# Window attention block: the last group's write to DRAM in front of group 6's reads, output stores behind all reads, and the order of two evictions and one attention changed

## The chip, the cores and the metric

The kernel runs on 1 core of a Trainium2 chip, in float32. The metric is the device time of one execution in microseconds; the time of a kernel is the median of its runs.

## The reference, cut to what matters

The input x is 32 images of 64 channels, 16 x 16 pixels. Five residual steps follow one another:

```
x = x + dwconv3x3(x) * s + b                      # per channel
x = x + W2 relu(W1 x)                             # 64 -> 128 -> 64 channels, scale and bias folded in
x = x + windowed_attention(x)                     # 7 x 7 windows, 4 heads of 16 channels
x = x + dwconv3x3(x) * s + b
x = x + W2 relu(W1 x)
```

The attention is linear: q and k are made positive, cubed and rescaled per token to their old norm, kv = sum over the window of k v, y = q kv / (q sum(k)), then a 5 x 5 convolution of v inside each window is added and the result goes through a projection.

## The kernel before

The images are worked on in 8 groups (NG) of four. Each group goes through two stages: m = 0 to 7 is the first convolution and feed-forward of group m, m = 8 to 15 the second of group m - 8. Between them lies the attention of the group. A convolution needs the image rows with channels and row shifts on the partitions, so three reads from DRAM (L303, 240, 256 and 240 KB, one for each row shift) fill a buffer xc, of which there are NB = 4. For the second stage the result of the attention, x3 (two buffers), is first written to a DRAM tensor mid (L322, 256 KB) and read back in the rows' layout.

Each engine has its instructions in an order written out by hand, and waits for semaphores that count finished results; an engine that waits holds up all that stands behind it.

- **SyncE** (lines 314 to 329) issues, for group c: from c = 5 on an output store of group c - 5 (L315), then the wait for x3 of group c, its write, the wait until the write has landed (mid_out), the wait until the xc buffer is free (conv_ps), and the three reads. Behind the loop stand the stores of groups 3 to 7. The last half group is stored by ScalarE (L613).
- **TensorE** works in steps n. Step n has the convolution, feed-forward and projections of several groups: conv(m) (L646), ffn1 (L668), ffn2 (L674), query (L716), kv_full (L731), kv_rest (L744), key_value_full and key_value_rest (L793, L801), q_norms (L757, L761), attend (L820, L827: q times kv of one group), window_conv (L848, L857: the 5 x 5 convolution of v, in six chunks, two of them in step 5 and three in step 9), turn_y (L770, L774: y transposed) and project (L883). After step 10 a list without a loop follows (L968 to L997). attend(6, 11) waits for y of group 5 (y_ready, L813), as it writes the same PSUM banks. The last group's second stage is cut into two halves (conv(15) with js = 0:1 and 1:2).
- **ScalarE** (L535 to L613) evicts from PSUM: first (L421, convolution), hidden (L428, one activation for each half of the hidden layer), take_v_full, take_v_rest, take_q_norms (L478), take_fm (L507 or L511, the chunks of the window convolution), take_yt (L518, y transposed); it also squares k and q (k_square, k_sixth L456, q_square, q_sixth). In step 5 take_fm(0) stands in front of k_sixth and hidden, in step 9 take_yt(3) behind take_q_norms(7). query in step 5 waits for take_fm(1) (L713).
- **VectorE** makes y (take_y, L1144 to L1158), the last x3 of groups 4 to 7 (third, L1123 to L1130), the evictions of the second stage (second, L1113) and half of the late hidden layers (L1109). **GpSimd** cubes k (L355) and q, adds the window convolution to y (L374, L376) and makes x3 of groups 0 to 3.

Of the kernel before, what the change touches and what calls it, by code (L numbers as in the profile page):

```python
# [15 lines left out]
NG = 8  # L16
GP = 2
# [118 lines left out]
def window_block_kernel(nc, x, taps_in, weights, consts, tables, out):  # L136
# [9 lines left out]
    def by_channel(t):  # L146
        return t.rearrange("(g j a) c h w -> g (a c) j (h w)", j=GP, a=2)

    with ExitStack() as ctx:
# [26 lines left out]
        def ww(name, p=128):  # L176
# [57 lines left out]
        conv_ps, x1_ready, h_ps, f_ps, x2_ready = (sem("conv_ps"), sem("x1_ready"), sem("h_ps"), sem("f_ps"),  # L234
                                                   sem("x2_ready"))
# [58 lines left out]
        @block.sync  # L294
        def _(eng):
            def rows(src, m):

                b, g = m % NB, m % NG
                dst = xc[:, b].rearrange("p k n -> p k n")
                for dy in (1, 0, 2):  # L300
                    to = slice(max(0, 1 - dy) * HW, PX - max(0, dy - 1) * HW)
                    of = slice(max(0, dy - 1) * HW, PX - max(0, 1 - dy) * HW)
                    eng.dma_start(dst[32 * dy:32 * dy + 32, :, to], by_row(src)[:, 8 * g:8 * g + 8, of]).then_inc(xc_in[b], 16)  # L303

            rows(x, 0)
            eng.dma_start(wts[:, :], weights).then_inc(w_in, 16)
            rows(x, 1)
            eng.dma_start(tab[:, :], tables).then_inc(t_in, 16)
            rows(x, 2)
            rows(x, 3)  # L310
            for m in range(NB, NG):
                eng.wait_ge(conv_ps, m - NB + 1)
                rows(x, m)
            def store(c, js):
                eng.dma_start(by_channel(out)[c][:, js], flat(x2[:, c]).rearrange("p (j n) -> p j n", j=GP)[:, js]).then_inc(stored, 16)  # L315

            for c in range(NG):
                if c >= 5:
                    eng.wait_ge(x2_ready, NG + c - 4)
                    store(c - 5, slice(0, GP))  # L320
                eng.wait_ge(x3_ready, c + 1)
                eng.dma_start(by_channel(mid)[c], x3[:, c % 2, :].rearrange("p (j n) -> p j n", j=GP)).then_inc(mid_out, 16)  # L322
                eng.wait_ge(mid_out, 16 * (c + 1))
                eng.wait_ge(conv_ps, NG + c - NB + 1)
                rows(mid, NG + c)
            for c in range(3, NG):
                eng.wait_ge(x2_ready, NG + c + 1)
                store(c, slice(0, GP if c < NG - 1 else 1))
            eng.wait_ge(stored, 16 * (NG + 1))
# [80 lines left out]
        def _(eng):  # L410
# [12 lines left out]
            def hidden(m):  # L423
                for a in range(2 if m < 12 else 1):
                    eng.wait_ge(h_ps, 2 * m + a + 1)
                    if m >= 2 and a == 0:
                        eng.wait_ge(f_ps, m - 1)
                    eng.activation(hid[:, m % 2, a, :], bank(hidden_bank(m) + a), ACT.Relu, bias=ww(f"fb1_{m // NG}")).then_inc(h_ready[a], 1)  # L428
# [70 lines left out]
            def take_fm(e):  # L499
                half, part = FM_CHUNKS[e]  # L500
                eng.wait_ge(fm_ps, e + 1)
                gs = slice(4 * half, 4 * half + 4)
                if part < 2:
                    for wx in range(2):
                        src = bank(P_B + wx).rearrange("p (d s h) -> p s d h", d=8, h=NH)
                        dst = fm[:, wx, gs, :, 32 * part:32 * part + 32].rearrange("p g s (d h) -> p (g s) d h", h=NH)
                        last = eng.activation(dst, src, ACT.Copy)  # L507
                else:
                    src = bank(spare(5 + 4 * half)).rearrange("p (d s h) -> p s d h", d=HD, h=NH)
                    dst = fmr[:, gs].rearrange("p g s (d h) -> p (g s) d h", h=NH)  # L510
                    last = eng.activation(dst, src, ACT.Copy)  # L511
                last.then_inc(fm_ready, 1)

            def take_yt(c):
                eng.wait_ge(yt_ps, c + 1)
                if c >= 2:
                    eng.wait_ge(pj_ps, c - 1)
                eng.activation(yt[:, c % 2, :], bank(P_B), ACT.Copy).then_inc(yt_ready, 1)  # L518
# [35 lines left out]
            for n in range(5, 12):  # L554
                m = conv_of(n)
                if n - 2 < NG:
                    k_square(n - 2)
                if n == 5:
                    take_fm(FM_REST_SLOT[n])
                if m is not None and n > 5:  # L560
                    first(m)
                if 7 <= n < 11:
                    take_projected(n - 7)
                if n - 2 < NG:
                    k_sixth(n - 2)
                if m is not None:
                    hidden(m)
                if n in FM_SLOT:
                    take_fm(FM_SLOT[n])
                if n - 2 < NG:  # L570
                    q_sixth(n - 2)
                if n - 2 < NG + 1:
                    root(n - 2)
                if m is not None and m < NG:
                    second(m)
                if n == 9:
                    take_fm(FM_REST_SLOT[n])
                if n - 2 < NG:
                    take_q_norms(n - 2)
                if n - 1 < NG:  # L580
                    take_v_rest(n - 1)
                if n == 9:
                    take_yt(n - 6)
                    take_fm(FM_LAST)
                if n >= 6 and n != 9:
                    take_yt(n - 6)
                if n - 1 < NG:
                    take_v_full(n - 1)
                    q_square(n - 1)
# [27 lines left out]
        def _(eng):  # L617
# [102 lines left out]
            def kv_full(g, n):  # L720
                eng.wait_ge(x2_ready, g + 1)
                if g >= 1:
                    eng.wait_ge(kfull_ready, g)
                    eng.wait_ge(v_ready, g)
                if 0 <= n - 5:
                    eng.wait_ge(y_ready, n - 4)
                for j in range(GP):
                    for wy in range(2):
                        for a, wx in QUADRANTS:
                            at = place(wy, wx)  # L730
                            last = eng.matmul(bank(P_A + a)[64 * wx:64 * wx + 64, 128 * (2 * j + wy):128 * (2 * j + wy) + 128],  # L731
                                              x2[64 * a:64 * a + 64, g, j, at:at + 64], wkv[64 * a:64 * a + 64], start=True, stop=True)
                last.then_inc(full_ps, 1)
# [191 lines left out]
            for n in range(5, 11):  # L925
                m = conv_of(n)
                if n == 5:
                    ffn1(m, n)
                    attend(n - 5, n)
                    key_value_full(n - 3, n)  # L930
                    window_conv(FM_REST_SLOT[n], n)
                else:
                    if m is not None:
                        conv(m, n)
                    if n - 3 < NG:
                        key_value_full(n - 3, n)
                    if n >= 7:
                        project(n - 7, n)
                    if m is not None:
                        ffn1(m, n)  # L940
                    attend(n - 5, n)
                if n in FM_SLOT:
                    window_conv(FM_SLOT[n], n)
                    if m is not None:
                        ffn2(m)
                    if n - 1 < NG:
                        query(n - 1, n)
                else:
                    if n - 1 < NG:
                        query(n - 1, n)  # L950
                    if m is not None:
                        ffn2(m)
                if n == 9:
                    window_conv(FM_REST_SLOT[n], n)
                    turn_y(n - 6, n)
                if n - 1 < NG:
                    kv_rest(n - 1, n)
                if n - 3 < NG:
                    key_value_rest(n - 3)
                if n - 2 < NG:  # L960
                    q_norms(n - 2)
                if n == 9:
                    window_conv(FM_LAST, n)
                elif n >= 6:
                    turn_y(n - 6, n)
                if n - 1 < NG:
                    kv_full(n - 1, n)
            conv(10, 11)  # L968
            attend(6, 11)
            project(4, 11)  # L970
            ffn1(10, 11)
            turn_y(5, 11)
# [382 lines left out]
```

## Time and profile before

| what | value |
|---|---|
| median of 2 timed runs | 179.88 us (179.56 to 180.2) |
| profiled execution, its own time | 180.93 us |
| its span, first to last instruction | 177.8 us |
| mean granted TensorE clock | 0.978 |
| TensorE busy | 158.7 us (89%) |
| VectorE, ScalarE, GpSimd busy | 103.7, 83.7, 57.5 us |
| DMA | 18.77 MB, 106 GB/s on the mean |

The profile is of one execution. Times in its rows are microseconds from the start of its span; some 3.1 us of its own time lie outside the span. PE is TensorE, DVE VectorE, ACT ScalarE, POOL GpSimd, SP SyncE, and SPq SyncE's queue, which issues DMAs; the time of a row of SPq is that of the issue, not of the transfer. The granted clock is a share of TensorE's full speed of 2.4 GHz.

### The profile page before, as it was taken

The numbers are of one execution on the slowest core, as the hardware profiler recorded it, in microseconds if no ns is written. First come the engines' busy times: TensorE is split into PE (matmuls) and PEld (weight loads), VectorE is DVE, ScalarE is ACT, GpSimd is POOL, SyncE is SP. The second block draws the span as 40 slices with busy tenths as digits, with TensorE's granted clock in tenths as the row PEclk, the third lists the DMA queues.
The fourth block names the chain that finished last, engine by engine and source line by source line (L and its number), as shares of the span: only waits on it lengthen the run. The fifth ranks groups of instructions, "written<-read, shape, count | busy, mean of one in ns | idle before, by whom it ended". The sixth has DMA issues, their size and how long they took to land.

```text
span 177.8 us, 6668 instructions
## 1 busy us (share of the span) xinstructions
PE 158.7 (89%) x2840; PEld 77.7 (44%) x2840; DVE 103.7 (58%) x270; ACT 83.7 (47%) x178; POOL 57.5 (32%) x75
## 2 busy tenths in 40 slices
PE   6987999899898799999996799979999999795694
PEld 3322242627274664583383554764354343131331
DVE  1157363958687498598587785941468857060033
ACT  2036769494936565755745427623424051141122
POOL 3000018261817303364926908800723230000000
PEclk9999999999999999999999969999999999999789
DMA  6999999900000000000153180270161296696603
GB/s 148 293 260 269 216 215 208 215 17 6 0 4 4 4 4 4 0 4 4 56 126 58 65 173 4 77 159 4 54 157 23 69 271 143 182 259 143 209 0 118
DMA packets 18028, 18.77 MB, mean 106 GB/s; under 512 B 1104, under 2 KB 17744, under 8 KB 17872
## 3 DMA queue, kind: packets, MB, share of 16 engines
q1 hardware_dynamic: 17568, 17.83, 42.7%
q10 hardware_dynamic: 432, 0.52, 1.2%
q8 instruction: 22, 0.36, 0.9%
q14 instruction: 6, 0.05, 0.1%
HBM read 14.16 MB, written 4.19 MB: 103 GB/s over the span
## 4 chain that ended last, share of the span: by engine, by line
PE 56%; DMA 8%; ACT 5%; DVE 4%; issue 4%; SPq 2%; POOL 1%; ACTq 0%; DVEq 0%; POOLq 0%
PE ps L646 12%; PE ps L668 6%; PE ps L674 5%; DMA mid<-x 5%; PE ps L731 4%; PE ps L770 3%; PE ps L757 3%; PE ps L883 3%; PE ps L716 3%; DMA xc<-mid 3%; PE ps L820 2%; PE ps L801 2%; PE ps L857 2%; PE ps L827 2%; PE ps L848 2%
## 5 line engine op out<-in xcount | busy, mean ns | idle before, releaser
L646 PE MATMUL ps<-xc,dwf 96*32 96x480 f32 (+3 forms) x408 | 43.7, 563 | 6.1 <-DMA xc<-mid 5.1
L368 POOL TENSOR_TENSOR qt<-q 128x512 f32<-128x512 f32 x8 | 10.7, 1337 | 59.3 <-ACT q L462 59.3
L646 PEld LDWEIGHTS ps<-xc,dwf 96*32 96x32 f32 x408 | 12.2, 111 | 34.4 <-issue 24.2
L421 ACT ACTIVATE x<-ps,wts 128x512 f32<-128x512 f32 x15 | 10.3, 685 | 22.0 <-PE ps L646 22.0
L668 PE MATMUL ps<-x,w1s 64*128 64x512 f32 x60 | 17.6, 670 | 2.9 <-DVE kvm L1104 1.4
L428 ACT ACTIVATE hid<-ps,wts 128x512 f32<-128x512 f32 x27 | 17.2, 683 | 5.3 <-PE ps L668 5.3
L674 PE MATMUL ps<-hid,w2s 128*64 128x512 f32 x60 | 17.7, 614 | 0.9 <-ACT hid L428 0.9
L1058 DVE TENSOR_REDUCE nrm<-k 128x10 f32<-128x640 f32 x8 | 6.6, 820 | 14.2 <-ACT k L456 14.2
L355 POOL TENSOR_TENSOR k<-k 128x640 f32<-128x640 f32 x8 | 12.4, 1548 | 3.4 <-ACT k L450 3.4
L374 POOL TENSOR_TENSOR y<-y,fm 128x512 f32<-128x512 f32 x8 | 10.2, 1272 | 10.0 <-DVE y L1158 6.9
L1109 DVE TENSOR_SCALAR hid<-ps,wts 128x512 f32<-128x512 f32 x3 | 2.3, 751 | 16.1 <-PE ps L668 16.0
L731 PE MATMUL ps<-wts,x 64*64 64x128 f32 x256 | 11.2, 294 | 0.3 <-DVE y L1158 0.3
L757 PEld LDWEIGHTS ps<-cst,q 64*64 64x64 f32 x512 | 10.8, 134 | 1.5 <-ACT q L470 0.9
L757 PE MATMUL ps<-cst,q 64*64 64x1 f32 x512 | 10.1, 192 | 0.3 <-ACT q L470 0.3
L731 PEld LDWEIGHTS ps<-wts,x 64*64 64x64 f32 x256 | 8.7, 143 | 3.2 <-issue 3.2
L361 POOL TENSOR_TENSOR vm<-vrest,cst 128x640 f32<-128x640 f32 x8 | 10.1, 1263 | 0.0
L716 PE MATMUL ps<-x,wts 64*64 64x512 f32 x32 | 8.6, 612 | 1.4 <-DVE kvm L1091 1.4
L668 PEld LDWEIGHTS ps<-x,w1s 64*128 64x128 f32 x60 | 4.8, 193 | 11.3 <-issue 6.3
L620 PE MATMUL ps<-x 128*128 128x512 f32 x12 | 7.8, 818 | 1.5 <-DVE x L1161 1.5
L1091 DVE TENSOR_TENSOR kvm<-ps,cst 128x544 f32<-128x544 f32 x8 | 5.7, 716 | 5.0 <-PE ps L793 5.0
L1104 DVE TENSOR_TENSOR kvm<-ps,cst 128x680 f32<-128x680 f32 x8 | 6.9, 861 | 2.8 <-issue 2.0
L433 ACT ACTIVATE vfull<-ps,cst 128x512 f32<-128x512 f32 x8 | 5.5, 687 | 6.3 <-DVE kraw L1022 6.3
(139 smaller groups left out, 278.3 us busy)
## 6 DMA issues: line engine op xcount, KB each, us to landing
xc<-in_x SPq DMA_DIRECT2D x16, 240.0 KB, 10.9
xc<-mid SPq DMA_DIRECT2D x16, 240.0 KB, 4.3
xc<-in_x SPq DMA_DIRECT2D x8, 256.0 KB, 10.1
mid<-x SPq DMA_DIRECT2D x8, 256.0 KB, 2.6
xc<-mid SPq DMA_DIRECT2D x8, 256.0 KB, 3.4
out<-x SPq DMA_DIRECT2D x7, 256.0 KB, 4.6
tab<-in_tables SPq DMA_DIRECT2D x1, 1024.0 KB, 11.6
wts<-in_weights SPq DMA_DIRECT2D x1, 644.0 KB, 7.6
```

The lines of the kernel that those rows point to most:

```text
L355: eng.tensor_tensor(k3[:, :], k2[:, :], k1[:, :], ALU.mult).then_inc(k3_ready, 1)
L361: eng.tensor_tensor(vm[:, g % 2, :, :, 0:C], vrest[:, g].unsqueeze(2).broadcast_to([128, 2, 5, C]), cc("mask5").unsqueeze(1).unsqueeze(3). ...
L368: eng.tensor_tensor(qt[:, g % QB, 0:GC], q2[:, g % 2, 0:GC], q1[:, :], ALU.mult).then_inc(qt_ready, 1)
L374: eng.tensor_tensor(full, full, fm[:, :, c].rearrange("p x s c -> p x (s c)"), ALU.add)
L421: eng.activation(x1[:, m % 2, :], bank(m % 2), ACT.Identity, bias=ww(f"dwb_{m // NG}")).then_inc(x1_ready, 1)
L428: eng.activation(hid[:, m % 2, a, :], bank(hidden_bank(m) + a), ACT.Relu, bias=ww(f"fb1_{m // NG}")).then_inc(h_ready[a], 1)
L646: last = eng.matmul(out_ps[32 * q:32 * q + 32, :, :, to], dwf[:, s, q % 2, i, :], src[:, :, :, of], start=(i == 0), stop=False, skip_group ...
L668: eng.matmul(bank(hidden_bank(m) + a), w1s[p, s, :], x1[p, m % 2, :], start=True, stop=True).then_inc(h_ps, 1)
L674: last = eng.matmul(bank(m % 2)[64 * a:64 * a + 64], w2s[:, s, :], hid[:, m % 2, a, :], start=False, stop=True, skip_group_check=True)
L716: last = eng.matmul(bank(P_B + 1)[p].rearrange("p (j n) -> p j n", j=GP), ww("wq")[p], x2[p, g, :, 0:PX], start=True, stop=True)
L731: last = eng.matmul(bank(P_A + a)[64 * wx:64 * wx + 64, 128 * (2 * j + wy):128 * (2 * j + wy) + 128], x2[64 * a:64 * a + 64, g, j, at:at + ...
L757: eng.matmul(bank(P_H + a)[64 * h:64 * h + 64, at:at + 1], src[p, of:of + 64], one[p], start=True, stop=True)
```

## The change

SyncE: no output store is issued inside the loop any more. The write of group 7 is issued inside the turn of group 6, behind the waits for group 6's write and buffer, in front of group 6's reads; the turn of group 7 has only its wait and its reads. All eight stores stand behind the loop. ScalarE: in step 5 take_fm(0) moves behind k_sixth and hidden; in step 9 take_yt(3) moves in front of take_q_norms(7). TensorE: attend(6, 11) moves in front of conv(10, 11). No instruction and no transfer is added or removed.

```diff
@@ -314,16 +314,19 @@
             def store(c, js):
                 eng.dma_start(by_channel(out)[c][:, js], flat(x2[:, c]).rearrange("p (j n) -> p j n", j=GP)[:, js]).then_inc(stored, 16)
 
-            for c in range(NG):
-                if c >= 5:
-                    eng.wait_ge(x2_ready, NG + c - 4)
-                    store(c - 5, slice(0, GP))
+            def write(c):
                 eng.wait_ge(x3_ready, c + 1)
                 eng.dma_start(by_channel(mid)[c], x3[:, c % 2, :].rearrange("p (j n) -> p j n", j=GP)).then_inc(mid_out, 16)
+
+            for c in range(NG):
+                if c < NG - 1:
+                    write(c)
                 eng.wait_ge(mid_out, 16 * (c + 1))
                 eng.wait_ge(conv_ps, NG + c - NB + 1)
+                if c == NG - 2:
+                    write(NG - 1)
                 rows(mid, NG + c)
-            for c in range(3, NG):
+            for c in range(NG):
                 eng.wait_ge(x2_ready, NG + c + 1)
                 store(c, slice(0, GP if c < NG - 1 else 1))
             eng.wait_ge(stored, 16 * (NG + 1))
@@ -555,8 +558,6 @@
                 m = conv_of(n)
                 if n - 2 < NG:
                     k_square(n - 2)
-                if n == 5:
-                    take_fm(FM_REST_SLOT[n])
                 if m is not None and n > 5:
                     first(m)
                 if 7 <= n < 11:
@@ -565,6 +566,8 @@
                     k_sixth(n - 2)
                 if m is not None:
                     hidden(m)
+                if n == 5:
+                    take_fm(FM_REST_SLOT[n])
                 if n in FM_SLOT:
                     take_fm(FM_SLOT[n])
                 if n - 2 < NG:
@@ -575,12 +578,12 @@
                     second(m)
                 if n == 9:
                     take_fm(FM_REST_SLOT[n])
+                    take_yt(n - 6)
                 if n - 2 < NG:
                     take_q_norms(n - 2)
                 if n - 1 < NG:
                     take_v_rest(n - 1)
                 if n == 9:
-                    take_yt(n - 6)
                     take_fm(FM_LAST)
                 if n >= 6 and n != 9:
                     take_yt(n - 6)
@@ -965,8 +968,8 @@
                     turn_y(n - 6, n)
                 if n - 1 < NG:
                     kv_full(n - 1, n)
+            attend(6, 11)
             conv(10, 11)
-            attend(6, 11)
             project(4, 11)
             ffn1(10, 11)
             turn_y(5, 11)
```

## Rows read from the trace of the kernel before

**Rows 1.** Timeline of SyncE's queue, 85 to 178 us: start, us, line, transfer, count
```profile
138.49 0.38 SPq L322 DMA_DIRECT2D mid<-x  x1
...
141.07 1.33 SPq L303 DMA_DIRECT2D xc<-mid  x3
...
144.75 0.38 SPq L322 DMA_DIRECT2D mid<-x  x1
...
147.47 1.31 SPq L303 DMA_DIRECT2D xc<-mid  x3
...
148.82 0.45 SPq L315 DMA_DIRECT2D out<-x  x1
...
162.05 13.31 SPq L315 DMA_DIRECT2D out<-x  x5
```

**Rows 2.** Chain that ended last, 147 to 178 us: start, us, what
```profile
149.31 4.83 DMA mid<-x
...
156.28 4.40 DMA mid<-x
...
161.56 4.48 DMA xc<-mid
...
166.08 2.13 PE ps L646 x24
...
170.22 1.38 PE ps L646 x24
...
175.17 0.47 ACT x L611
```

**Rows 3.** Busy time by stretch: engines, then granted clock, DMA share, GB/s
```profile
161.00:165.00 4.00, 1.26 (x16) 0.15 (x4) 0.00 (x0) 0.69 (x1) 0.00 (x0) 1.00 0.84 188
...
165.00:167.50 2.50, 1.42 (x20) 0.85 (x24) 0.00 (x0) 0.00 (x0) 0.00 (x0) 0.84 0.98 316
...
166.85:170.15 3.30, 3.30 (x21) 0.86 (x13) 0.00 (x0) 0.47 (x1) 0.00 (x0) 0.51 0.14 48
```

**Rows 4.** Timeline of the tail: start, us, engine, line, count, idle before, releaser
```profile
147.57 0.25 DVE L1130 SCALAR_TENSOR_TENSOR x<-ps,projc,x 128x28 f32<-128x28 f32 x1
...
150.47 0.26 DVE L1130 SCALAR_TENSOR_TENSOR x<-ps,projc,x 128x28 f32<-128x28 f32 x1
...
152.96 2.68 PE L646 MATMUL ps<-xc,dwf 96*32 96x512 f32 x24 [1.31 <-DMA xc<-mid]
...
159.58 2.68 PE L646 MATMUL ps<-xc,dwf 96*32 96x512 f32 x24
```

**Rows 5.** Timeline of step 5
```profile
56.48 1.55 POOL L355 TENSOR_TENSOR k<-k 128x640 f32<-128x640 f32 x1 [0.73 <-ACT k L450]
...
59.59 1.13 PE L848 MATMUL ps<-vfull,tab 64*64 64x64 f32 x62
...
59.81 0.60 ACT L511 ACTIVATE fmr<-ps 128x512 f32<-128x512 f32 x1 [3.40 <-PE ps L857]
...
60.93 1.26 ACT L428 ACTIVATE hid<-ps,wts 128x512 f32<-128x512 f32 x2
...
61.66 1.65 PE L674 MATMUL ps<-hid,w2s 128*64 128x512 f32 x4 [0.94 <-ACT hid L428]
...
62.07 1.09 ACT L507 ACTIVATE fm<-ps 128x512 f32<-128x512 f32 x2
...
63.31 0.65 PE L716 MATMUL ps<-x,wts 64*64 64x512 f32 x2
```

**Rows 6.** Timeline of step 9
```profile
118.66 0.59 ACT L518 ACTIVATE yt<-ps 128x512 f32<-128x512 f32 x1
...
119.50 1.16 PE L848 MATMUL ps<-vfull,tab 64*64 64x64 f32 x64 [1.00 <-ACT yt L518]
```

**Rows 7.** Timeline of steps 10 and 11
```profile
129.98 2.68 PE L646 MATMUL ps<-xc,dwf 96*32 96x512 f32 x24
...
130.28 0.28 DVE L1158 TENSOR_TENSOR y<-ps,den 128x128 f32<-128x128 f32 x1
```

## The prediction, made before the changed kernel ran

> **What bounds the kernel now.** I read the busy shares first: TensorE is busy for 89% of the span, so most of the time is TensorE's own order, and only a stretch where it idles can give much. Then SyncE's queue over the second half, where the reader is to see a ring that turns once a group: a write of x3 to DRAM (L322), a wait for it, three reads back (L303), and from group 5 on an output store (L315) in front of the write [rows 1]. A write into an empty queue is back after 141.07 - 138.49 = 2.6 us [rows 1]. Then the chain of waits in the tail: it leaves TensorE at about 148 us and runs through the write of group 6 (4.8 us), the reads of group 6, the write of group 7 (4.4 us) and the reads of group 7 before TensorE goes on at 166.08; the last eviction ends at 175.17 + 0.47 = 175.64 [rows 2]. So the tail is bound by DMA trips in series. Last the busy time by stretch: in the four microseconds from 161 the engines moved 188 GB/s x 4 = 752 KB, which is group 7's reads alone (736 KB of 1024 bytes, 754 KB), at a DMA share of 0.84, so in 3.3 to 3.4 us: I take 3.3 us of moving, 229 GB/s. The stores behind them went at 316 GB/s [rows 3]. After the pause TensorE's granted clock is 0.51 for 3.3 us, the lower of its two levels (1.2 GHz); ahead of it, it was 1.00 [rows 3].
>
> **The two evictions.** In step 5 ScalarE holds take_fm(0) in front of the hidden layer's eviction. take_fm(0) needs TensorE's window convolution, so hidden(5) starts at 60.93, though its matmuls stand in front of that convolution, and ffn2 waits 0.94 us, and again for the second half [rows 5]. After: k_sixth waits for GpSimd's cube (56.48 + 1.55 = 58.03) and takes 0.5 to 0.7 (it lies between 60.41 and 60.93 now), hidden 1.26: done at 60.0; take_fm(0), 0.60, at 60.6, all beside the window convolutions, which end at 59.59 + 1.13 = 60.72. ffn2 starts there without a stall. What is late next is take_fm(1): it needs the same end, 60.72, and lasts 1.09, and query needs it, so query starts at about 61.95 in place of 63.31 [rows 5]: gain 1.36 (from 0, if another wait fills in, to 1.5). In step 9 TensorE waits 1.00 us for take_yt(3), which stands behind take_q_norms(7) on ScalarE and so behind q_norms on TensorE itself [rows 6]. Its input, turn_y(3), stands in front of q_norms, so with the call moved the 0.59 us of eviction lie beside q_norms and the wait goes: gain 1.00 (from 0 to 1.0). Behind both places GpSimd, VectorE and ScalarE hang on TensorE's results, so I let the whole rest move: 2.36 us.
>
> **The attention.** Now conv(10) runs from 129.98 and attend(6) behind it. attend(6) needs y of group 5, which VectorE finishes at 130.28 + 0.28 = 130.56 [rows 7]; moved in front it holds TensorE from about 130.05 to 130.65: 0.6 us, with conv, projection and all else queued behind it (price from 0 to 1.2, twice that). attend(6) itself comes 2.68 - 0.6 = 2.1 us earlier, and y of group 6 with it, but VectorE then waits for the projection, which is 0.6 later; only group 4's write gains, and its reads were in time anyway. I take the loss: TensorE is 2.36 - 0.6 = 1.76 us earlier in the tail.
>
> **SyncE's queue.** Group 5's write waits for x3 at 144.75, now 142.99. No store is queued in front; it lands 2.6 later (2.7 before [rows 1]), at 145.6. Group 5's reads are issued there, until 146.9, and land 152.96 - 147.47 = 5.45 after the first issue [rows 1, 4]: 151.05. Group 6's write needs x3 at 147.57 + 0.25 - 1.76 = 146.06 [rows 4], so only SyncE holds it: 146.95. Before, from the issue of the reads to this write's landing it was 149.31 + 4.83 - 147.47 = 6.67 [rows 1, 2]; the 262 KB store that lay between goes, 0.8 us at 316 GB/s (from 0 to 1.1): 5.87, landing 151.45. Now group 7's write is issued first. Its x3 is ready at 150.47 + 0.26 - 1.76 = 148.97 [rows 4], so the added wait costs nothing, with 2.5 us of cover; queued behind it on SyncE are group 6's reads, and each microsecond beyond the cover would go to the end. The write takes 0.47 to issue, and its 262 KB go in front of the reads: reads issued at 151.95, landing 5.45 + 0.3 later (most of the write's 0.8 us of moving lies in the reads' own start; from 0 to 0.8): 157.7. The write lands 2.6 us (empty queue) to 4.8 us (busy queue) after 151.45, at 154.1 to 156.3; I take 154.5, nearer to the empty one, as nothing is in front of it. Group 7's reads are then issued and stand behind group 6's: they land 3.3 us of moving after those, at 161.0, if issued by 161.0 - 5.45 = 155.55 (at 156.3 it costs 0.7). So group 7's write has left the chain, and of the trip of group 7's reads the moving is left.
>
> The Trainium skill's page "DMA: Bandwidth & Descriptors", section "Anatomy of one DMA", says for the GpSimd path that a DMA costs about 2.0 us plus its bytes at 436 GB/s: by it group 7's reads would move in 1.7 us, land at 159.4, and TensorE's own end of conv(14), 160.4, would bind, 0.65 us better. The trace differs (229 GB/s in these reads [rows 3]), and the measurement decides.
>
> **TensorE behind it.** conv(12) ends at 152.96 - 1.31 - 1.76 = 149.9, conv(13) starts with its reads at 151.05, and from conv(13) to conv(14) it takes 159.58 - 152.96 = 6.6 [rows 4]: 157.65, level with group 6's reads at 157.7. conv(14) takes 2.7, to 160.4. The first half of conv(15) starts at 161.05: 166.08 - 161.05 = 5.03 gained. TensorE's pauses are then 1.1 and 0.6 us in place of 1.3 and 3.8, and after the pause of 1.31 the clock stayed at 1.00 [rows 3, 4]; so I expect the upper level throughout: 3.30 x (1 - 0.51) = 1.62 us more (the half convolution alone is 2.13 at the low level and 1.38 at the high one [rows 2, 3]; from 0 to 1.7). The final eviction ends at 175.64 - 6.65 = 169.0.
>
> **The stores.** All eight now stand behind the reads; before, three were out earlier and five came from 162.05 on [rows 1]. Six need only results done before 159; 6 x 262 KB = 1.57 MB at 316 GB/s is 5.0 us behind the reads' 160.3: drained at 165.3, some 3.5 us in front of the last ones, which land in an empty queue as now. Cost 0.
>
> **Sum.** 1.36 + 1.00 - 0.60 on TensorE, 3.27 through the queue (5.03 less these 1.76), 1.62 for the clock: 6.65. The span of 177.8 becomes 171.15, the profiled execution's 180.93 becomes 174.3. The median of the two timed runs, 179.88, lies 1.05 below the profiled execution; taken from it: 173.2.
>
> **Rivals.** (a) Group 7's write lands late. It counts only when all engines are through with it, and three reads stand behind it on the same engines. If it came back only with them, at 157.7, group 7's reads would take their full 5.45 from there and land at 163.15: 2.15 lost, TensorE idle for 2.8 us, and if the clock falls, 1.62 more: 179.88 - 2.88 = 177.0. For it: the two writes of the chain took 4.8 and 4.4 us [rows 2]. Against: those had reads in front of them, not behind. The Trainium skill's same page, section "Latency and other measured facts", puts an access to DRAM at 0.2 us on average and 2 us at high load, which speaks for a late receipt; by it the landing would come 1.8 us later than in an empty queue, at 155.85, and cost 0.3 us. (b) The TensorE gains don't carry: another engine or a buffer fills the two stalls. Then 2.36 is lost: 175.6. For it: other engines carry a good part of each step. Against: each of their operations there starts from a TensorE result. (c) The stores take the place of the reads. Place: the queue after 160.3; price: the time that the 1.57 MB still need when the last half stores are issued at about 169. It decides when the stores move at less than 1.57 MB in 8.7 us, 180 GB/s. At 90 GB/s the 2.1 MB of all stores need 23 us, to 183.6, 5.8 beyond the present end: 185.7, slower. Against it: 316 GB/s with the same kind of store [rows 3]. (d) The queue gives nothing: SyncE blocks on x3 of group 7 until the gain is used up, and 1.76 of TensorE is left: 178.1. It needs the 2.5 us of cover gone and 3 us of delay more, in VectorE, which no row shows.
>
> **How the numbers follow.** Mine 0.72, (a) 0.12, (b) 0.09, (c) 0.03, (d) 0.04. With the good ends (no pause at the attention, 0.6; reads in time for TensorE's own order, 0.65; the store's 1.1) it is 170.9; with the bad ends of my case (eviction gains halved, 1.2; the store's term 0, 0.8; the write's landing at 156.3, 0.7) 175.9. That also takes in (b), so the range is 171.0 to 176.0. About 2%, 3.6 us, is what a measurement of this kernel tells from no change: faster needs under 176.3. Mine and (b) lie there and half of (a), where the clock holds: 0.87; (d) and the rest of (a): 0.10; (c): 0.03.
>
> **What would show it.** Right: SyncE's L322 of group 7 directly in front of a group of L303, two groups of reads with no write between them and within 3 us of each other; TensorE's idle at the half convolution under 1 us and the clock at 1.00 to the end; no stall at L674 of step 5 nor at the window convolution of step 9; some 0.6 us idle in front of attend(6), ended by VectorE; the first six stores drained before the last are issued. Wrong: group 7's write landing after more than 4.8 us, a clock below 1.00 after 160 us, or busy DMA engines when the last store is issued.

## The result, and the profile after

| | before | after |
|---|---|---|
| median of the timed runs | 179.81 us (10 runs) | 174.49 us (11 runs, 172.97 to 176.0) |
| ratio | 1 | 0.970 (95% interval 0.9663 to 0.9737) |
| profiled execution, its own time | 180.93 us | 173.63 us |
| its span | 177.8 us | 171.8 us |
| mean granted TensorE clock | 0.978 | 0.990 |

The change is faster: 3.0%, or 5.3 us between the medians. The prediction had 173.2 us, 6.65 us gained, in a range of 171.0 to 176.0. In the profiled execution the last eviction ends at 169.22 + 0.47 = 169.69 in place of 175.64, 5.95 earlier. Its own time lies 0.9 below the median of its kernel, and that of before 1.1 above, so the spans differ by more than the medians. The ratios here and below leave out, for each kernel, the executions more than 1.5% above its fastest.

SyncE's queue in the tail, the answer to [rows 1] (start, us of issuing, line, transfer, count; neighbours are merged):

```profile
143.49 0.38 SPq L319 DMA_DIRECT2D mid<-x  x1
145.65 1.29 SPq L303 DMA_DIRECT2D xc<-mid  x3
146.98 4.88 SPq L319 DMA_DIRECT2D mid<-x  x2
151.91 4.74 SPq L303 DMA_DIRECT2D xc<-mid  x6
156.69 12.72 SPq L315 DMA_DIRECT2D out<-x  x8
```

The stores are gone from between the writes. The row of 146.98 holds two writes: group 6's, issued at once, and group 7's at 151.49, when group 6's has landed. The next row holds six reads, group 6's from 151.91 and group 7's from 155.36, and then come the eight stores. The chain that ended last, as in [rows 2]:

```profile
146.98 4.49 DMA mid<-x
...
151.49 3.85 DMA mid<-x
...
156.20 5.52 DMA xc<-mid
...
161.76 1.45 PE ps L649 x24
163.21 1.06 PE ps L671 x4
164.27 1.38 PE ps L649 x24
...
169.22 0.47 ACT x L614
```

Both writes are still in it, 4.49 and 3.85 us, but they stand one directly behind the other; before, the issue of group 6's reads and of a store lay between, 156.28 - 154.14 = 2.1 us [rows 2]. The last read takes 5.52 us from its issue where it took 4.48 [rows 2]: group 6's reads now stand in front of it, which the chain doesn't name, as it follows the issue. The whole way from group 5's write, 143.49, to the end of the last eviction is 26.20 us; before it was 175.64 - 144.75 = 30.89. The two half convolutions and ffn1 take 1.45, 1.06 and 1.38. The busy time by stretch, as in [rows 3] (engines, granted clock, DMA share, GB/s):

```profile
151.90:158.80 6.90, 5.69 (x37) 1.56 (x29) 3.00 (x4) 2.06 (x3) 0.00 (x0) 1.00 0.87 212
...
161.80:164.50 2.70, 2.70 (x36) 1.15 (x40) 0.15 (x1) 1.10 (x3) 0.00 (x0) 1.00 1.08 380
...
166.00:169.00 3.00, 3.00 (x20) 0.94 (x16) 2.27 (x5) 0.95 (x2) 0.00 (x0) 1.00 0.00 0
```

While the two groups of reads wait in the queue the engines move 212 GB/s with a share of 0.87, so there are gaps; the stores behind them move 380 GB/s; the queue is empty from 166 to 169, ahead of the last half stores, and the clock stays at 1.00. TensorE's pauses in the tail, as in [rows 4], with attend(6) ahead of them, as in [rows 7]:

```profile
128.71 0.70 PE L823 MATMUL ps<-kvm,qt 64*64 64x68 f32 x32 [0.65 <-DVE y L1161]
...
151.02 2.68 PE L649 MATMUL ps<-xc,dwf 96*32 96x512 f32 x24 [0.64 <-DMA xc<-mid]
...
158.80 2.68 PE L649 MATMUL ps<-xc,dwf 96*32 96x512 f32 x24 [1.21 <-DMA xc<-mid]
...
161.76 1.45 PE L649 MATMUL ps<-xc,dwf 96*32 96x256 f32 x24 [0.29 <-DMA xc<-mid]
```

attend(6) waits 0.65 us for VectorE, conv(13) 0.64, conv(14) 1.21 and the half convolution 0.29 for reads. The two places on ScalarE, step 5 as in [rows 5]:

```profile
60.55 1.08 PE L677 MATMUL ps<-hid,w2s 128*64 128x512 f32 x4
60.70 1.08 ACT L510 ACTIVATE fm<-ps 128x512 f32<-128x512 f32 x2 [0.36 <-PE ps L851]
...
61.92 0.65 PE L719 MATMUL ps<-x,wts 64*64 64x512 f32 x2 [0.30 <-ACT fm L510]
```

ffn2 has no wait, take_fm(1) follows the end of the window convolution and query follows take_fm(1), at 61.92. Step 9 as in [rows 6]:

```profile
115.88 0.60 ACT L521 ACTIVATE yt<-ps 128x512 f32<-128x512 f32 x1 [0.43 <-PE ps L777]
...
117.53 1.14 PE L851 MATMUL ps<-vfull,tab 64*64 64x64 f32 x64
```

take_yt(3) is done while q_norms runs, and the window convolution has no wait.

### The profile page after: what moved, and what is told of

Its sections match the earlier page's. It is cut to its first block and busy times, and to the rows that moved or that the text cites. A ratio compares the mean times of both kernels' runs of the same rounds, so it can differ in the third digit from the quotient of the medians.

```text
span 171.8 us, 6668 instructions
## 1 busy us (share of the span) xinstructions
PE 156.3 (91%) x2840; PEld 76.6 (45%) x2840; DVE 103.9 (60%) x270; ACT 83.8 (49%) x178; POOL 57.5 (33%) x75
## 2 busy tenths in 40 slices
DMA packets 18028, 18.77 MB, mean 109 GB/s; under 512 B 1104, under 2 KB 17744, under 8 KB 17872
## 5 line engine op out<-in xcount | busy, mean ns | idle before, releaser
L671 PE MATMUL ps<-x,w1s 64*128 64x512 f32 x60 | 16.7, 637 | 2.9 <-DVE kvm L1107 1.4
L677 PE MATMUL ps<-hid,w2s 128*64 128x512 f32 x60 | 17.2, 614 | 0.0
L459 ACT ACTIVATE k<-k 128x640 f32<-128x640 f32 x8 | 5.9, 736 | 5.7 <-POOL k L358 5.7
```

What stands on the lines that cost most here:

```text
L671: eng.matmul(bank(hidden_bank(m) + a), w1s[p, s, :], x1[p, m % 2, :], start=True, stop=True).then_inc(h_ps, 1)
L677: last = eng.matmul(bank(m % 2)[64 * a:64 * a + 64], w2s[:, s, :], hid[:, m % 2, a, :], start=False, stop=True, skip_group_check=True)
```

## The experiments

Each ratio is to the kernel before, run beside it on the same chip, with its 95% interval; 0.01 is 1.8 us. Four kernels of a group ran together.

**The three parts alone.** The SyncE edits as they stand in the diff, put into the kernel before:

> The kernel before with SyncE's edits alone. Theory A (the queue gives most: two DMA trips in series become one and the clock holds): 3.0 us from the queue and 1.7 from the clock, so about 175.1 us, 0.974 of the kernel before, granted clock 1.00 from 160 us on. Theory B (the gain is TensorE's: evictions and attention): 179 us or more.

ScalarE's two calls alone:

> The kernel before with ScalarE's two moved evictions alone. Theory A: TensorE reaches conv(9) 2.0 us earlier, as in the changed kernel, and the tail moves with it, since group 5's write starts from a TensorE result: about 177.8 us, 0.989. Theory B: more than 3 us. Theory C (the tail is set by DMA trips alone, what TensorE gains ahead of it is waited away): 179.8 us, TensorE's pause in front of the last convolution 2 us longer.

TensorE's `attend(6, 11)` in front of `conv(10, 11)` alone:

> The kernel before with TensorE's moved attention alone. Theory A: TensorE waits 0.65 us for y of group 5 and all behind it is 0.6 us later: 180.4 us, 1.003. Theory B: the earlier y of group 6 lets x3 and its write come earlier, 1 us or more gained: 178.8 us.

And the changed kernel with the attention back:

```diff
-            attend(6, 11)
             conv(10, 11)
+            attend(6, 11)
```

> The changed kernel with the attention back behind conv(10). Theory A: 0.6 us faster than the changed kernel, about 173.9 us, 0.967 of the kernel before; group 5's write is issued 0.6 us earlier. Theory B: slower than the changed kernel by 1 us, 175.5 us.

| kernel | ratio | 95% interval |
|---|---|---|
| queue alone | 0.9706 | 0.9626 to 0.9786 |
| evictions alone | 0.9929 | 0.9877 to 0.998 |
| attention alone | 1.0075 | 1.003 to 1.012 |
| changed kernel, attention back | 0.9605 | 0.954 to 0.9669 |

The queue gives all that the whole change gives: 5.3 us of 179.8. The evictions give 1.3 us and the attention costs 1.3 us; the product of the three, 0.9706 x 0.9929 x 1.0075 = 0.971, is the 0.970 of the whole. Theory B falls in each of the four. Theory C, that the tail waits away what TensorE gains, falls with the evictions, whose interval leaves out 1; theory A's 0.989 lies in it, though the middle is less. Of the attention back, theory A had group 5's write 0.6 us earlier: in its profile it comes at 143.45 in place of 143.49, but there conv(5) already starts 0.54 late (46.66 in place of 46.12); counted from conv(5) it is 0.58 earlier.

**Which edit of the queue.** The stores back inside the loop:

```diff
             for c in range(NG):
+                if c >= 5:
+                    eng.wait_ge(x2_ready, NG + c - 4)
+                    store(c - 5, slice(0, GP))
                 if c < NG - 1:
                     write(c)
...
-            for c in range(NG):
+            for c in range(3, NG):
```

> The changed kernel with three output stores back inside the loop, in front of the writes of groups 5, 6 and in front of the turn of group 7. Theory A: the store in front of group 6's write costs 0.8 us, and the one in front of group 7's reads adds its moving, 0.8 us, to their landing: about 176 us, 0.979 of the kernel before. Rival (the stores were hidden, only the order of the last write counts): 174.5 us.

Measured 0.9783 (0.9724 to 0.9843). Its queue, and the last read in its chain:

```profile
144.03 0.38 SPq L319 DMA_DIRECT2D mid<-x  x1
...
147.56 0.45 SPq L315 DMA_DIRECT2D out<-x  x1
...
155.87 0.45 SPq L315 DMA_DIRECT2D out<-x  x1
```

```profile
157.44 6.66 DMA xc<-mid
```

From group 5's write at 144.03 the half convolution's reads land at 157.44 + 6.66 = 164.10, 20.07 us behind; without the stores it is 161.72 - 143.49 = 18.23. In a second profile of the changed kernel, c1_changed_again, it is 162.58 - 143.50 = 19.08. So three stores between, two of them on the way to the last read, cost 1.0 to 1.8 us in the profiles and 0.8%, 1.5 us, between the ratios: theory A holds in place, and its 1.6 us in size.

Group 7's write back behind group 6's reads, with the stores at the end:

```diff
             for c in range(NG):
-                if c < NG - 1:
-                    write(c)
+                write(c)
                 eng.wait_ge(mid_out, 16 * (c + 1))
                 eng.wait_ge(conv_ps, NG + c - NB + 1)
-                if c == NG - 2:
-                    write(NG - 1)
                 rows(mid, NG + c)
```

> The changed kernel with group 7's write back behind group 6's reads, stores still at the end. Theory A: group 7's write lands behind group 6's reads, at about 157.5, and its reads land 5.4 us later, at 163: 1.5 us later than in the changed kernel; TensorE idles some 2.7 us in front of the last convolution, and if the clock falls, 1.6 more: 176 to 177.6 us. Rival (the order of the last write is hidden, the stores were all): 174.5 us.

Measured 0.9945 (0.9905 to 0.9985), 2.5% or 4.4 us over the changed kernel: more than theory A said, and the rival falls. The chain in its tail, and the stretch behind the pause:

```profile
147.13 4.85 DMA mid<-x
...
153.98 4.25 DMA mid<-x
...
159.09 4.69 DMA xc<-mid
...
163.82 2.68 PE ps L646 x24
166.50 2.01 PE ps L668 x4
168.51 2.16 PE ps L646 x24
```

```profile
163.80:168.00 4.20, 4.18 (x28) 1.48 (x28) 0.00 (x0) 0.47 (x1) 0.00 (x0) 0.50 0.81 286
```

The reads of group 7 land at 163.78, 2.06 us later than in the changed kernel, as theory A had it but for 0.5. The clock is at 0.50 from there, and the price of that is the part that was too small: 2.68 + 2.01 + 2.16 = 6.85 for the half convolution, ffn1 and the other half, against 1.45 + 1.06 + 1.38 = 3.89. It is 2.96 and not 1.6, as here the other half too ran for the most part at the lower level (1.2 GHz); in the kernel before it had the upper one again [rows 2]. 2.06 + 2.96 is the whole 5.02 between the ends, 174.71 and 169.69; against the second profile of the changed kernel it is 1.20 + 2.96, 4.16 between the ends.

Why group 7's write lands later is in the same chain. It lands 158.23 - 151.98 = 6.25 us behind group 6's; in the changed kernel that was 155.34 - 151.47 = 3.87. Of the 2.4 us between, 2.0 pass before it is issued, at 153.98, while SyncE issues group 6's three reads, and 0.4 are its own trip, 4.25 in place of 3.85. So what the reads in front cost the write is for the most part SyncE's time and not the transfers'.

Reads first and the write right behind them, without a wait between:

```diff
-                if c == NG - 2:
-                    write(NG - 1)
                 rows(mid, NG + c)
+                if c == NG - 2:
+                    write(NG - 1)
```

> The changed kernel with group 6's reads issued first and group 7's write right behind them. Theory A: group 6's reads land 1.1 us earlier (5.4 us after their issue), so conv(14) has no wait, but the write lands only behind them, at 157.5 or later, and group 7's reads take a full trip: 163, TensorE idle 2.7 us: 176 us. Rival (issue order within the queue is without effect, transfers share the engines): like the changed kernel, 174.5 us.

Measured 0.9917 (0.9875 to 0.9959), 2.2% over the changed kernel. The order of issue inside the one queue counts; the rival falls. Theory A's 176 us, 0.979 of the kernel before, was 1.3% too low.

**A better order.** Group 7's write as soon as its x3 is ready, on a semaphore `mid_last` of its own:

```diff
                 if c < NG - 1:
                     write(c)
-                eng.wait_ge(mid_out, 16 * (c + 1))
-                eng.wait_ge(conv_ps, NG + c - NB + 1)
                 if c == NG - 2:
                     write(NG - 1)
+                if c < NG - 1:
+                    eng.wait_ge(mid_out, 16 * (c + 1))
+                else:
+                    eng.wait_ge(mid_last, 16)
+                eng.wait_ge(conv_ps, NG + c - NB + 1)
                 rows(mid, NG + c)
```

> The changed kernel with group 7's write issued as soon as its x3 is ready, behind group 6's write and ahead of the wait for its landing, on a semaphore of its own. Theory A: the write moves in the shadow of group 6's reads of before and of the write's receipt, group 6's reads are issued 0.4 us earlier and no longer shared with the write, and land at 157.0 to 157.6 in place of 158.8, group 7's at 160.5 in place of 161.7: 1 us faster than the changed kernel, 173.4 us, 0.965. Rival (the two writes side by side delay group 6's receipt as much): 174.5 us.

Measured 0.9628 (0.9563 to 0.9694), as theory A had it. Then four kernels side by side: the changed kernel, the attention back, the early write, and both edits.

> The changed kernel itself once more, on the same chip as the next three, so that they can be set beside it: 0.970 of the kernel before.

> The changed kernel with the attention back behind conv(10), beside the changed kernel on one chip. Theory A: from conv(9) to conv(11) 18.8 us in place of 19.5, and 0.4% less time, 0.966. Rival (what TensorE gains is waited away in front of group 7's reads): 0.970.

> The changed kernel with group 7's write issued as soon as its x3 is ready, beside the changed kernel on one chip. Theory A: from group 5's write to the end of the last eviction 25.6 us or less in place of 26.2, and 0.4 to 0.7% less time: 0.964 to 0.966. Rival: 0.970.

> Both: group 7's write as soon as its x3 is ready and the attention back behind conv(10). Theory A: the two gains add, as one lies on TensorE ahead of group 5's write and the other behind it: 0.959 to 0.962, faster than the kernel before and the changed kernel. Rival (one hides the other): no better than the better of the two.

| kernel | ratio | 95% interval |
|---|---|---|
| changed kernel | 0.9699 | 0.964 to 0.9757 |
| attention back | 0.9604 | 0.9526 to 0.9681 |
| early write | 0.9632 | 0.9566 to 0.9698 |
| both | 0.9649 | 0.9605 to 0.9692 |

The attention back gives 1% in both groups and the early write 0.7% in both, though the intervals overlap. Both together give no more than one: theory A's sum fails there. From group 5's write to the last eviction's end the two profiles of the early write show 25.6 and 26.3 us, where theory A had 25.6 or less. The profile of both edits shows where to look (the queue; then conv(8), which opens step 9, with the stretch of low clock around it, in this kernel and in the kernel with the attention back alone):

```profile
144.33 0.38 SPq L319 DMA_DIRECT2D mid<-x  x1
...
147.82 2.88 SPq L319 DMA_DIRECT2D mid<-x  x2
152.38 4.25 SPq L303 DMA_DIRECT2D xc<-mid  x6
```

```profile
104.07 4.53 PE L653 MATMUL ps<-xc,dwf 96*32 96x512 f32 x24
```

```profile
101.10:107.80 6.70, 6.08 (x58) 2.67 (x58) 5.61 (x12) 2.43 (x4) 1.86 (x4) 0.50 0.52 115
```

```profile
103.98 3.41 PE L649 MATMUL ps<-xc,dwf 96*32 96x512 f32 x24
```

```profile
102.10:105.50 3.40, 3.40 (x40) 1.94 (x44) 2.77 (x5) 0.61 (x2) 0.00 (x0) 0.50 0.95 194
```

From group 5's write to the last eviction's end it is 169.28 + 0.47 - 144.33 = 25.4 us, the shortest of all profiles (26.2 and 27.1 in the two of the changed kernel), so the tail did get shorter. But the write itself is issued 0.8 us later than in the changed kernel, since conv(8) takes 4.53 us in place of 3.41 or 3.25: the stretch of low clock around it is twice as long, 6.7 us in place of 3.4. It is so in most executions of this kernel. With one stretch of 3.4 us the profile of the attention back has a mean granted clock of 0.990, with the longer one the profile of both edits has 0.980; five of the six executions of both edits lie at 0.979 or 0.980, and of the ten that count for the attention back, in its two groups, one does. So the two gains don't hide one another: both are there in the profile (conv(9) to conv(11) takes 138.93 - 120.16 = 18.77 us, as with the attention back alone), and what is lost is lost ahead of them. Both edits act only behind this stretch, so how it comes to be longer with them is open. The lowest ratio measured is that of the attention back alone.

## Why the prediction held, and which terms were off

**The queue: right in place, and in size within its interval.** 3.27 through the queue and 1.62 for the clock were forecast, 4.89; alone it measured 0.9706, 5.3 us (3.8 to 6.7). The links: group 5's write landed 2.14 us after its issue (2.6); its reads 5.37 (5.45); group 6's write 151.47 - 145.65 = 5.82 after the first of them (5.87, with the store's 0.8 taken out); the half convolution, ffn1 and all behind it took 169.69 - 161.76 = 7.93 in place of 9.56, so 1.63 for the clock (1.62). The cover of the added wait was there: x3 of group 7 was ready at 149.46, 2.0 us ahead of group 6's landing. The write order is the edit that counts: without it the way from group 5's write to the end is 174.71 - 143.63 = 31.1 us, no shorter than in the kernel before.

That the sum came out so near is in part luck, as misses cancel: from group 5's write to the landing of group 7's reads 18.0 us were forecast and 18.2 measured, with group 6's reads 1.1 late (below), group 5's write 0.5 early and group 7's reads 0.3 closer behind group 6's. In the second profile of the changed kernel this way is 19.1. One sign missed too: the two groups' first reads were issued 155.36 - 151.91 = 3.45 us apart and not within 3.

**The landing of group 7's write** was taken at 154.5 and came at 155.34, 3.85 us after its issue. Group 7's reads, issued at 155.36, would alone have been back 5.45 later, at 160.8, ahead of the 161.72 at which they were through behind group 6's: the late landing cost nothing, and rival (a) did not come about. The chain of the profile still runs through this write, which the prediction had out of it; by these times group 6's reads in front are what the last read waited for. The second profile agrees: there the write took 3.18 us, and the reads behind it, issued at 154.74, were still through only at 162.58:

```profile
151.54 3.18 DMA mid<-x
...
155.66 6.92 DMA xc<-mid
```

The Trainium skill's page "DMA: Bandwidth & Descriptors", section "Latency and other measured facts", had spoken for a late landing; the trace agrees in kind, 3.85 and 3.18 us with reads behind it against 2.14 for group 5's write in an empty queue. From the page's other rule, section "Anatomy of one DMA", came the estimate of 1.7 us for the moving of group 7's reads; the trace shows 2.9 between the two groups' landings (158.8 and 161.72) and the second profile 3.5, for which 3.3 stood in the sum: the measurement decides.

**Group 6's reads: 1.1 us too late.** "Landing 5.45 + 0.3 later" is the step of the queue that failed: conv(14) started on them at 158.80, 6.9 us after their issue. SyncE took 1.73 us to issue the second of the three, from 152.42 to 154.15, where such an issue otherwise takes 0.3 to 0.5 (the reads' line between 151 and 157: durations in ns, lowest, median and highest), and in the same stretch, from 152.3 to 153.8, one block of instructions was loaded on a queue of its own (0.02 MB):

```profile
L303 SPq DMA_DIRECT2D xc<-mid x6: 303/452/1725, 151.9 to 156.2; - x6
```

```profile
q8 instruction: 1, 0.02, 9.9%
```

The third read, issued at 154.19, landed 4.6 us later, where the last of three took 4.2 to 4.6 in the kernel before: the long issue's 1.3 us too much are the size of the delay, and the write in front can be only a small part of it. With the early write, issued 2 us ahead of these reads, one of their issues is just as long, 1.91 us, and conv(14) starts on them 159.10 - 152.38 = 6.7 us after the first:

```profile
L303 SPq DMA_DIRECT2D xc<-mid x6: 320/452/1910, 152.4 to 156.2; - x6
```

In the kernel before the longest issue there was 0.73. The timing ties the long issues to the load: in the fourteen profiles every issue of a read of mid that took 0.6 us or more, 32 of them, ended 0.2 to 0.4 us after such a block was in, whichever of the three reads it was. No run moved the load away. Nor is it all that can make these reads late: in the second profile of the early write none of the three issues was long, and conv(14) still started 7.8 us after the first; why stays open. The Trainium skill's page "Runtime: NRT & Kernel Launch", section "Instruction fetch mechanics", says that instructions come in blocks of 16 KiB through a DMA queue of the sequencer's own, mostly hidden; here, by this timing, it was not hidden.

**The evictions: right in the trace, too large on the chip.** Between starts of convolutions, where the clock is the same: conv(5) to conv(6) took 67.14 - 46.22 = 20.92 before and 65.76 - 46.12 = 19.64 after, 1.28 gained (1.36 forecast); from conv(8)'s end to conv(9) 12.73 and 11.56, 1.17 gained (1.00). Alone on the chip they gave 1.3 us, interval 0.4 to 2.2, not 2.36: the step "I let the whole rest move" is the one that is off. A part of it is seen in the profiles: conv(8) and the stretch of low clock at the end of step 8 and the start of step 9, before and after:

```profile
105.17 2.69 PE L646 MATMUL ps<-xc,dwf 96*32 96x512 f32 x24
```

```profile
101.90:105.20 3.30, 2.99 (x50) 2.31 (x47) 2.77 (x9) 0.60 (x1) 0.64 (x1) 0.50 0.73 165
```

```profile
103.79 3.25 PE L649 MATMUL ps<-xc,dwf 96*32 96x512 f32 x24
```

```profile
101.60:104.90 3.30, 3.02 (x40) 2.01 (x44) 2.67 (x6) 0.31 (x2) 0.00 (x0) 0.50 0.84 212
```

TensorE reached conv(8) 1.4 us earlier, but the low clock lasted as long at nearly the same time, so more of conv(8) lay in it: 3.25 us in place of 2.69, and 0.56 was given back. The granted clocks of the other executions point the same way. A stretch of 3.4 us at 0.50 takes 0.5 x 3.4 / 178 = 0.01 off the mean of a span; of the executions in the ratio, nine of the ten with the evictions alone lie at 0.969 to 0.971, and the eleven of the kernel before beside them at 0.978 to 0.990. So in most of them one more such stretch stood against the gain. Where it fell, and whether it is the whole 1.1 us that is missing, stays open.

**The attention: right in sign, too small.** 0.6 us was forecast; conv(9) to conv(11) took 139.35 - 120.59 = 18.76 before and 138.09 - 118.60 = 19.49 after: 0.73, of which 0.65 is the wait. On the chip it cost 0.75% alone (0.3 to 1.2%) and gave about 1% back when undone: 1.3 to 1.7 us with intervals down to 0.5. The difference is the same in the other profiles of the two orders in which the clock was 1.00 there (19.48 against 18.77). For the price above it the granted clock is a candidate: 0.977 on the mean of the executions with the attention alone against 0.983 before, and 0.992 with it back against 0.988 in the changed kernel beside it, which is 0.6 to 1.0 us of a span; that this is the price is not shown.

**The rivals.** (b), that the TensorE gains don't carry, came about by half. (c) did not: the first six stores had landed by 165.7 (165.3 forecast) and the queue was empty until the last ones. (d) did not.

So of the three edits one makes the gain, one adds some 0.7% and one takes as much away. Of the forecast's 6.65 the evictions' term was 1.1 too large, the attention's price 0.7 too small and the queue's term 0.4 too small: 1.4 too much, and 5.3 was measured. Of these misses only the evictions' lies outside the interval of its run. The range held, but its lower end was 0.8 too low: the store's good end of 1.1 was taken off whole, though 0.8 of it stood in the sum already, so the three good ends give 171.7 and not 170.9.

## What to carry to other kernels

Where writes and reads of a ring wait for each other in turn, look at the last turn: a write whose data are ready can be issued ahead of the reads before it, so that it doesn't wait for their issue, and then two groups of reads stream back to back; the cover of its new wait, and the latest landing that still leaves no gap, are two numbers to work out beforehand. A move that puts an instruction in front of another engine's result costs its wait on every later instruction of an in-order engine, so undo it by itself when several edits are measured at once. And gains on TensorE ahead of a stretch of low clock are not to be added at face value.

## What the runs showed of the hardware that was not expected

The issue of a read of mid on SyncE, 0.3 to 0.5 us as a rule, took 0.7 to 1.95 us where a block of instructions was being loaded beside it, and ended 0.2 to 0.4 us after the load, in all fourteen profiles; in the changed kernel it was 1.73 us among group 6's reads. The granted clock fell to 0.50 for about 3.4 us around the start of conv(8) in the profiles of both kernels, though TensorE was never idle there for over 1.5 us at a time, and conv(8) took 2.69 to 4.53 us in the rows above, by how it lay to this stretch. In a kernel that differs from the changed one only behind this place, the one with both edits, the stretch was 6.7 us long; one execution of the changed kernel and three with the attention back had a mean clock of 1.00, with no such stretch.
